# The first convolution's output transposed by VectorE and brought back through DRAM, in a graph network on one core

### What is the reference?

```python
def conv(x, adj, W):                  # W: 512 x 256
    return relu(concatenate([x, adj @ x], axis=1) @ W)

h  = conv(x, adj, W1)
x1 = layernorm(x + conv(h, adj, W2))
g  = x1 @ W
s  = where(S + eye > 0, g @ U @ g.T, -inf)     # S is adj here
out = layernorm(x1 + ((S + eye) * softmax(s)) @ g)
```

### Which lines change?

The transposes on TensorE are taken out. At step 10 VectorE transposes `outT` within blocks of 32 x 32 into `src_raw`, at step 11 ScalarE's queue stores this to a new DRAM tensor, and four loads on SyncE's queue bring it back into `src_raw`, so that the blocks come to their places. SyncE issues them at step 0 of the next block's walk. ScalarE and VectorE split the tiles from `src_raw` at step 15, for the last block at step 14. As `src_raw` is in use longer, the load of the next block's features moves from step 0 to step 4, and W2 is loaded into another buffer.

```diff
 CH = 512
+Q = 4
+B = P // Q
 NC = N // CH
...
         w1_raw, wa_raw = rows[:, 0:2, :, :].rearrange("p a k n -> p (a k) n"), x1
-        w2_raw = as_tiles(src_raw[:, :, :])
+        w2_raw = w1_raw
         zP, mP = (projP[i][:, :].rearrange("p (f n) -> p f n", f=FT) for i in range(2))
...
         veps_ready, rstd_ready, x1_ready = sem("veps_ready"), sem("rstd_ready"), sem("x1_ready")
+        h1_flipped, h1_out, h1_back = sem("h1_flipped"), sem("h1_out"), sem("h1_back")
         x1T_hi, x1T_lo, att_done = sem("x1T_hi"), sem("x1T_lo"), sem("att_done")
...
+        def made_step(e):
+
+            return STEPS - 2 if is_static(e) and e == NB - 1 else STEPS - 1
+
+        def h1_runs(f):
+
+            return src_raw[:, f, :].rearrange("p (a g r) -> p g a r", a=Q, g=TPB)
+
+        def h1_tiles(h, e, f):
+
+            return H[:, ds(TPB * e, TPB), h, f * P:(f + 1) * P].rearrange("p g (a r) -> p g a r", a=Q)
+
         block = ctx.enter_context(nc.Block())
...
+            def h1_bounce_in(e):
+
+                sp.wait_ge(h1_out, 16 * (e + 1))
+                for b in range(Q):
+                    sp.dma_start(src_raw[b * B:(b + 1) * B, :, :].rearrange("k f (a e) -> k f a e", a=Q),
+                                 h1_dram.rearrange("(a k) (f b e) -> b k f a e", a=Q, f=FT, b=Q)[b])\
+                        .then_inc(h1_back, 16)
+
             def epilogue1(e, j):
-                if j == 0:
+                if j == 0 and later(e):
+                    h1_bounce_in(e - 1)
+                if j == 4:
+                    if later(e):
+                        sp.wait_ge(made_lo[1], FT * e)
                     source(1, xT, e)
                 if is_static(e) and e == NB - 1 and j == 8:
-                    sp.wait_ge(src_lo[1], NB)
+                    sp.wait_ge(w_lo, 1)
                     sp.dma_start(w2_raw, w2).then_inc(w_in, 16)
...
             def epilogue2(e, j):
+                if is_static(e) and e == 0 and j == 0:
+                    h1_bounce_in(NB - 1)
                 if is_static(e) and e == 0 and j == 2:
...
                     sp.wait_ge(outT_out[1], 16 * NB)
+                    sp.wait_ge(made_lo[1], FT * NB)
                 if j == 2:
...
                     if later(e):
-                        act.wait_ge(turn_done[1], 2 * e)
+                        act.wait_ge(h1_flipped, FT * e)
                         act.wait_ge(outT_out[1], 16 * e)
...
                     copy(W[:, :, HI, :], w2_raw).then_inc(w_hi, 1)
-                if j == 12:
-                    for r in range(2):
-                        act.wait_ge(turn_done[1], 2 * e + r + 1)
-                        copy(H[:, ds(TPB * e + 2 * r, 2), HI, :],
-                             turnP[r][:, :].rearrange("p (t n) -> p t n", t=2)).then_inc(made_hi[1], 1)
+                if j == 11:
+                    act.wait_ge(h1_flipped, FT * e + FT)
+                    act.dma_start(h1_dram, src_raw[:, :, :].rearrange("p f n -> p (f n)")).then_inc(h1_out, 16)
+                if j == made_step(e):
+                    act.wait_ge(h1_back, 16 * Q * (e + 1))
+                    for f in range(FT):
+                        copy(h1_tiles(HI, e, f), h1_runs(f)).then_inc(made_hi[1], 1)
...
                     low(W[:, :, LO, :], w2_raw, W[:, :, HI, :]).then_inc(w_lo, 1)
-                if j == 12:
-                    made_low(1, H, turnP, e)
+                if j == 10:
+                    for f in range(FT):
+                        dve.wait_ge(outT_ready[1], FT * e + f + 1)
+                        nc.vector.transpose(src_raw[:, f, :].rearrange("p (b g r) -> p g b r", b=Q, g=TPB),
+                                            outT[:, f, :].rearrange("p (g b r) -> p g b r", b=Q, g=TPB))\
+                            .then_inc(h1_flipped, 1)
+                if j == made_step(e):
+                    for f in range(FT):
+                        dve.wait_ge(made_hi[1], FT * e + f + 1)
+                        low(h1_tiles(LO, e, f), h1_runs(f), h1_tiles(HI, e, f)).then_inc(made_lo[1], 1)
...
                     last.then_inc(proj_done[1], 1)
-                if j == 10:
-                    if not later(e):
-                        pe.wait_ge(constants, 2)
-                    for r in range(2):
-                        pe.wait_ge(outT_ready[1], 2 * e + 2)
-                        if later(e):
-                            pe.wait_ge(made_lo[1], 2 * e - 1 + r)
-                        for q in range(2):
-                            for f in range(FT):
-                                i = 2 * r + q
-                                last = nc.tensor.transpose(turnP[r][:, q * D + f * P:q * D + (f + 1) * P],
-                                                           outT[:, f, i * P:(i + 1) * P], ident[:, :])
-                        last.then_inc(turn_done[1], 1)
...
                 n = TPB * e + k
+                if is_static(e) and e == 0 and k == 0:
+                    pe.wait_ge(constants, 2)
                 pe.wait_ge(x1_ready, n + 1)
```

More of the change, by code:

```diff
@@ L52, in by_tile, with convolutions @@
     return rows.rearrange("p f (t n) -> p f t n", t=2)
-def convolutions(nc, keep, adjT, xT, x_nodes, x_rows, w1, w2, wa, waT, uT, h1T_dram, x1T_dram, x1_dram):
+def convolutions(nc, keep, adjT, xT, x_nodes, x_rows, w1, w2, wa, waT, uT, h1T_dram, h1_dram, x1T_dram, x1_dram):
     X, H, WA, M, ident = (keep[n] for n in ("X", "H", "WA", "M", "ident"))
@@ L725, in attention @@
     PPB = BODY // 2
-    Q = 4
-    B = P // Q
     Z = 4
@@ L1320, in build @@
     x1T = nc.dram_tensor("x1T", (NB, P, FT, 2, ROWS), F32, kind="Internal").ap()
+    h1 = nc.dram_tensor("h1d", (P, FT * ROWS), F32, kind="Internal").ap()
     x1 = nc.dram_tensor("x1d", (NT, P, D), F32, kind="Internal").ap()
@@ L1335, in build @@
             keep["WA"] = sb(first, "wa_parts", [P, FT, 2, D], F32R)
-            convolutions(nc, keep, adjT, xT, x_nodes, x_rows, w1, w2, wa, waT, uT, h1T, x1T, x1)
+            convolutions(nc, keep, adjT, xT, x_nodes, x_rows, w1, w2, wa, waT, uT, h1T, h1, x1T, x1)
         attention(nc, keep, adjN, x1, z, out)
```

### What does the profiler show before the change?

How to read it: one execution, slowest core, us unless ns; L and a number is a source line. 1 busy time by engine, 2 the same in 40 slices (tenths; PEclk the granted TensorE clock), 3 DMA queues, 4 the chain that set the end, 5 groups by cost and what they waited for, 6 DMA issues and landing times. The chain is left out here.

```text
span 1671.5 us, 28129 instructions
## 1 busy us (share of the span) xinstructions
PE 1640.1 (98%) x8288; PEld 1374.9 (82%) x8288; DVE 1028.5 (62%) x2482; ACT 731.6 (44%) x1438; POOL 543.4 (33%) x479
## 2 busy tenths in 40 slices
PE   8999999999999999999979999999999999999997
PEld 6888888888888888888868888888888888888876
DVE  5555454555566666566556776666766666766665
ACT  5554444455444444444324344344444344444343
POOL 0000000000000000000026666666676666666663
PEclk9999999999999999999999999999999999999999
DMA  7665555565556665566845555555555555555551
GB/s 284 221 199 191 181 198 178 188 200 190 203 187 217 217 211 191 201 222 218 295 146 169 165 184 184 172 178 186 177 175 183 176 175 182 185 174 178 182 171 54
DMA packets 173199, 317.06 MB, mean 190 GB/s; under 512 B 19040, under 2 KB 98912, under 8 KB 172256
## 3 DMA queue, kind: packets, MB, share of 16 engines
q1 hardware_dynamic: 166384, 300.75, 55.5%
q10 hardware_dynamic: 6768, 15.73, 2.5%
HBM read 263.98 MB, written 52.43 MB: 189 GB/s over the span
## 5 line engine op out<-in xcount | busy, mean ns | idle before, releaser
L421 DVE TENSOR_TENSOR adj_parts<-adj_raw,adj_parts 128x512 fp32r<-128x512 f32 x512 | 349.9, 692 | 315.3 <-ACT adj_parts L287 314.6
L287 ACT ACTIVATE adj_parts<-adj_raw 128x512 fp32r<-128x512 f32 x512 | 320.7, 631 | 392.9 <-PE aggP L552 390.0
L922 POOL TENSOR_TENSOR pm<-pm,adj 128x512 f32<-128x512 f32 x252 | 334.9, 1347 | 66.6 <-ACT pm L1007 60.5
L275 POOL TENSOR_TENSOR rstd<-veps,neg_half 128x1 f32<-128x1 f32 x32 | 18.0, 562 | 822.8 <-DVE veps L504 822.8
L1103 DVE CUSTOM_DVE_ANT_0 pm<-scoreP,bias 128x512 f32<-128x512 f32 x256 | 176.4, 689 | 169.0 <-PE scoreP L1213 166.2
L997 ACT ACTIVATE turned<-turn_att 128x512 fp32r<-128x512 f32 x124 | 74.3, 599 | 378.1 <-PE turn_att L1253 378.1
L927 POOL TENSOR_TENSOR flip_parts<-flip_raw,flip_parts 128x512 fp32r<-128x512 f32 x124 | 161.9, 1306 | 204.5 <-ACT flip_parts L1013 201.4
L1007 ACT ACTIVATE pm<-pm,nmax 128x512 f32<-128x512 f32 x256 | 182.1, 715 | 85.8 <-DVE nmax L1112 85.8
L550 PE MATMUL aggP<-adj_parts,node_x 128*128 128x512 f32 x512 | 201.6, 394 | 7.8 <-DVE adj_parts L421 7.8
L1211 PE MATMUL scoreP<-node_h,q 128*128 128x512 f32 x512 | 202.6, 396 | 1.2 <-DVE q L1055 1.2
L550 PE MATMUL aggP<-adj_parts,node_h 128*128 128x512 f32 x512 | 202.2, 395 | 0.0
(11 more groups left out here) (163 smaller groups left out, 2650.5 us busy)
## 6 DMA issues: line engine op xcount, KB each, us to landing
adj_raw<-adjT SPq DMA_DIRECT2D x256, 512.0 KB, 3.4
adj<-adjN SPq DMA_DIRECT2D x128, 512.0 KB, 4.0
zd<-adj SPq DMA_DIRECT2D x124, 256.0 KB, 2.3
flip_raw<-zd SPq DMA_DIRECT2D x496, 64.0 KB, 2.0
x1T<-src_parts ACTq DMA_DIRECT2D x7, 1024.0 KB, 8.8
node_h<-x1T SPq DMA_DIRECT2D x14, 512.0 KB, 6.3
src_raw<-xT SPq DMA_DIRECT2D x8, 512.0 KB, 4.9
h1T<-outT ACTq DMA_DIRECT2D x8, 512.0 KB, 3.6
```

The lines of the kernel that those rows point to most:

```text
L287: return nc.scalar.activation(out, value, ACT.Copy)
L421: return nc.vector.tensor_tensor(out, value, high.bitcast(F32), ALU.subtract)
L922: return nc.gpsimd.tensor_tensor(pm[:, slot(a), :], pm[:, slot(a), :], adj[:, a, :], ALU.mult)
```

### How fast was the old version?

| | before |
|---|---|
| time, median of three | 1672.41 us |
| profiled execution: time / span | 1673.26 us / 1671.5 us |
| TensorE busy | 1640.1 us (98%) |
| VectorE busy | 1028.5 us (62%) |
| ScalarE busy | 731.6 us (44%) |
| first convolution, 142 to 192 us: TensorE / VectorE / ScalarE busy | 50.00 / 25.69 / 24.23 us |
| the same stretch: granted clock, DMA share | 1.00, 0.58 |

### Faster or slower?

The kernel needs nearly the same time, 0.16% more.

The kernel became slightly slower, by 0.16%. In 20 runs each, the median went from 1671.85 to 1674.23 us, a ratio of 1.0016 (95% interval 1.0009 to 1.0023), where 1666.2 us was forecast. The runs of before lie between 1669.70 and 1672.97 us, those of the changed kernel between 1669.83 and 1677.91 us: the spread has gone from 3 to 8 us.

The account below looks back on a forecast made before the run. TensorE was taken to bound the kernel where the change acts. From 1672.4 us, minus 7.0 for the transposes, plus 0.8 for the last block's wait, came 1666.2 us, range 1664.8 to 1669.4.

Parts of the forecast that it names:

- The last block: Eighth block of the first convolution, tiles made in step 14: TensorE, wanting them at 451.44, was to wait 0.8 us.
- TensorE's gain: First convolution: removing eight transposes per block gives back 0.87 us each, 7.0 us in all, reaching the kernel's end.
- VectorE's extra work: Two block transposes per block, 0.70 us each, 11 us in all, in a stretch where VectorE idles: no cost.
- The round trip is hidden in seven blocks: First convolution, seven blocks: a store and four loads through DRAM, some 11 us, expected to be hidden.
- issued near 445: Last block's four loads: if landing at 450.5, about 2 us of copies and subtractions follow and the wait is 1.1 us.

### Why was the prediction wrong?

**Main cause.** The last block of the first convolution is needed by TensorE about 10.6 us after its store to DRAM is issued, and the round trip alone takes 11.8 us, with 2.0 us of splits behind it. TensorE stands for 3.2 us at step 14 of the second convolution's block 0, and when it goes on, the granted clock is at the lower of its two levels (1.2 GHz instead of 2.4; 0.50 to 0.60 in the profile's stretches), so the next matmuls start 0.43 us apart instead of 0.23. In three traces the stop and the slow matmuls cost 4.8, 6.3 and 6.9 us. With the wait in the last block taken away and all traffic kept, the kernel took 1668.29 us (10 runs, 1666.41 to 1668.88) beside 1674.26 us (11 runs, 1671.49 to 1675.42) for the whole change on the same chip: 6.0 us. With that one block alone sent through DRAM it took 1676.51 us, 5.1 above the kernel before.

**The sum, by medians, each beside the kernel before on its own chip.** With nobody waiting for any load: -4.8 us (1671.43 to 1666.60). With the first seven blocks waiting and the last not: -3.6 us (1671.89 to 1668.29), so their waits cost +1.2, which the runs do not tell from noise (the intervals of the two ratios, 0.9959 to 0.9982 and 0.9967 to 0.9986, overlap). With the last waiting too: +2.4 us (1671.89 to 1674.26), so its wait costs +6.0. The forecast of 1666.2 us was missed by 8.0: 5.2 from the last block (6.0 instead of 0.8), 2.2 from the gain (4.8 instead of 7.0), 1.2 from the seven blocks (nothing was allowed), less 0.6, as the kernel before took 1671.85 us in the 20 runs instead of 1672.4.

**TensorE's gain: right in the traces, smaller in the medians.** It was said that the transposes' 0.87 us per block, 7.0 us in all, come back because TensorE is full to the end. Where nobody waits for loads, a block takes 48.96 us (splits begin at 150.25, 199.21 and 248.16) where it took 49.88. From the first split of sums to the second convolution's last matmul that trace takes 818.7 - 55.2 = 763.5 us and that of before 826.7 - 56.1 = 770.6: 7.1 us, as forecast. TensorE is not full behind that (in the trace of before it is busy for 402.5 of the 412 us from 838 to 1250), but what follows the last matmul takes 844.8 us in both traces, so the gain reaches the end. Yet the medians of the two kernels differ by only 4.8 us; the traced execution of the one was 1.0 below its median, that of before 1.8 above. In the seven traces the part behind the second convolution takes 842.5 to 846.4 us, though no run here changed it. What makes it differ, and where the other 2.2 us of the gain went, stays open.

**VectorE's extra work costs nothing: right.** Its transposes of 128 x 512 took 0.67 to 0.71 us each, 16 of them. The kernel that kept them but did not wait for the loads has no idle time of TensorE between 85 and 470 us.

**The round trip is hidden in seven blocks: not hidden from ScalarE, and nearly so from TensorE.** The time for it was put at some 11 us, and 11.4 us from the store's issue to the split are there where nobody waits. But the round trip takes 11.4 to 13.8 us, so ScalarE waits for the data in most blocks, up to 2.3 us, and since it then comes late to the next sums, TensorE waits up to 1.0 us, 1.9 us in total in one trace and not at all in another. So the round trip does not fit; most of its lateness is taken up by the parts that TensorE has ready (in the first trace ScalarE waits 8.6 us for these blocks, and TensorE 1.9). By medians this costs 1.2 us; in the four traces with such waits the seven blocks gained 3.1, 5.9, 3.8 and 3.7 us of the 6.3 that they gain without, so 0.4 to 3.2 us were lost. It is not what spread the runs over 8 us: with these waits and none in the last block, 10 runs lie within 2.5 us.

**The last block: this is the step that failed.** The prediction held that the loads, "issued near 445", would land at 450.5 at the latest, against TensorE's need at 451.44, and put the wait at 0.8 us. The changed kernel runs 4.1 us ahead at this point (TensorE wants the tiles at 447.35), so on the clock of before its store was issued at 440.9, its first load at 446.3, and the data were there at 452.7. That is 2.2 us later than 450.5, 1.3 from the issue and 0.9 from the landing, and with the 1.1 us of wait that the prediction had for 450.5 it makes 3.3, where TensorE stood for 3.2. The price of a load's landing (4.1 to 7.7 us) had been read, but not added up with the store ahead of it, 5.4 us until it had landed and the first load could be issued, and with the four issues, 0.6 us each, behind one another on SyncE. The whole round trip took 11.8, 12.1 and 13.0 us in the three traces where this block was waited for, and the forecast left it 450.5 - 440.9 = 9.6. Nor has this block the 11.4 us of the others: its split stands at step 14 and not 15, 8.6 us after the store's issue where nobody waits.

The Trainium skill, page "DMA: Bandwidth & Descriptors", section "Anatomy of one DMA — SWDGE (gpsimd) path", puts most of a transfer's fixed cost of about 2 us on the receipt from the target memory, and speaks of a "surprisingly long delay especially when the write target is HBM". From the fit in that section of the Trainium skill, an estimate for 512 KB is 3.2 us. Here, on another path and beside the adjacency loads, 5.4 us were measured for the store, and the measurement decides.

**What the stop sets off was left out.** The prediction priced a wait at its own length. After stops of 3.2, 3.5 and 4.5 us, ahead of which TensorE had been at the full clock for more than 400 us, it came back at the lower clock in all three traces, and that added 1.6, 2.9 and 2.6 us. In the second of them twelve matmuls in a row start (453.74 - 448.62) / 12 = 0.427 us apart. This agrees with the Trainium skill, page "TensorE: Matmul & The Clock Gate", section "Wait — 56ns, not 53.3ns?", which has 426.7 ns for 512 columns at 1.2 GHz.

**Open.** With the last block's transposes back on TensorE the kernel took 1665.92 us against 1671.43, a gain of 5.5 us, where the kernel that has them on VectorE with no wait in that block gained 3.6. The reverse, by 0.9 us, was to be expected. The intervals of the two ratios (0.9952 to 0.9979 and 0.9967 to 0.9986) overlap, and nothing was run to tell this difference from chance.

### What carries over to other kernels?

A pipelined hand-over has its slack in the steady state; look for the one place where the pipeline runs out, as here the last block, whose result the next phase reads at once. Add up the whole chain there, the store's landing, each issue, the loads' landing and the work behind it, and count it against the time until the consumer wants it. One late transfer of eight decided the sign of the change: taking the last block out of a scheme that pays in the others (TensorE's transposes for that block alone, 1665.92 us) turned a loss of 2.4 us into a gain of 5.5, each measured beside the kernel before.

### What did the runs show of the hardware?

- A stop of TensorE of 3.2, 3.5 and 4.5 us after more than 400 us at the full clock was each time followed by the lower clock, for 3.4, 6.1 and 5.6 us of matmuls. A stop of 1.2 us, at the start of a block in the changed kernel's first trace, was not: the granted clock there stayed at 1.00.
- The issue of a load in 512-byte pieces into 32 partitions held SyncE's queue for 0.57 to 0.69 us in the two traces of the whole change, with single issues of 1.30 and 1.37 us in two others; a plain load of 512 KB held it for 0.33 us.
- A round trip of 512 KB through DRAM, from the store's issue to the first use, took 11.4 to 13.8 us; the shortest value is from a block where ScalarE did not have to wait. The store took 5.4 us of it to land in the last block of the first trace. The DMA share from 92 to 442 us is 0.67 to 0.68 in the kernels with the round trip in every block, and 0.58 in the kernel before.
- ScalarE copies a 128 x 512 tile into `node_h` from runs of 128 bytes in `src_raw` in 0.61 to 0.64 us, where the copy from `turnP` took 0.58 to 0.60; VectorE's subtraction takes 0.69 us where it took 0.68.
